# Query parts stored one by one and reloaded in 8 KB pieces, with the cross-attention bias moved off TensorE

### What is the reference?

```python
x = _layernorm(x + _L0_attn_ref(x, Wq, Wk, Wv))
x = _layernorm(x + _L0_xattn_ref(x, ctx, ctx, mask, W1, b1, W2, b2))
x = _layernorm(x + _L0_ffn_ref(x, Wg, W1, b1, Wo, bo))
...
q = (x @ Wq.T).reshape(B, S, NH, DK).transpose(0, 2, 1, 3)
k = x @ Wk.T
dist = jnp.einsum('bhqd,bkd->bhqk', q, k) * scale
...
qk = jnp.einsum('bqd,bkd->bqk', qp, kp) * scale
qk = qk + mask
```

### Which lines change?

The three query parts are stored as each becomes ready, in two transfers each (one for each half of the heads). In memory they lie as part, dimension, head, token, so that one partition's row of all 16 heads is one piece of 8 KB where it was sixteen pieces of 512 bytes. Three loads of 32 partitions replace six of 16; the first two wait for the parts 0 and 1 alone. The move of the maxima's rows (`mrows`) is issued behind the loads. In cross-attention the key bias is computed on all 128 partitions and added by GpSimd to the mask, one sequence ahead, in place of a product of depth 1 on TensorE. GpSimd issues the second half of the dispatch behind the residual sum `y1`.

```diff
+                def store_part(part, name):
+                    for c in range(DC):
+                        sp.dma_start(dram["q"][t.s2, part, :, c * P // DK:(c + 1) * P // DK].rearrange("d h s -> h d s"),
+                                     qpart[:, t.s2, part, c]).then_inc(sm[name], 16)
+
+                def load_parts(i, past):
+                    sp.dma_start(qstack[2 * i * DK:2 * (i + 1) * DK, t.s4],
+                                 dram["q"][t.s2, 0:past:past - 1].rearrange("t d h s -> t d (h s)")
+                                 ).then_inc(sm[f"q_stacked{t.s2}"], 16)
+
+                wait(sp, "q1_cast", done(t))
+                store_part(0, "q01_stored")
+                wait(sp, "q_split", 2 * t.n + 1)
+                store_part(1, "q01_stored")
+                wait(sp, "q_split", 2 * t.n + 2)
+                store_part(2, "q2_stored")
+                wait(sp, "q01_stored", done(t, 64))
+                wait(sp, "scored", done(t.back(4), UNITS))
+                load_parts(0, 2)
+                load_parts(1, 2)
+                wait(sp, "q2_stored", done(t, 32))
+                load_parts(2, 3)
             b = t.back(2)
             if active(b):
                 wait(sp, "m_copied", done(b))
                 sp.dma_start(qstack[KROWS:KROWS + MROWS, b.s4], mrows[:, b.s2]).then_inc(sm[f"m_stacked{b.s2}"], 16)
-            b = t
-            if active(b):
-                wait(sp, "q1_cast", done(b))
-                wait(sp, "q_split", done(b, 2))
-                sp.dma_start(dram["q"][b.s2].rearrange("t (c p) s -> p t c s", p=P), qpart[:, b.s2]
-                             ).then_inc(sm["q_stored"], 16)
-                wait(sp, "q_stored", done(b, 16))
-                wait(sp, "scored", done(b.back(4), UNITS))
-                for i, part in enumerate(QPART):
-                    sp.dma_start(qstack[i * DK:(i + 1) * DK, b.s4],
-                                 dram["q"][b.s2, part].rearrange("(h d) s -> d h s", d=DK)
-                                 ).then_inc(sm[f"q_stacked{b.s2}"], 16)
...
-                for c in range(QC):
-                    for k in range(2):
-                        pool.indirect_dma_start(
-                            out=dram["lists"], out_offset=bass.IndirectOffsetOnAxis(
-                                ap=slots[:, b7.s2, 2 * c + k:2 * c + k + 1], axis=0),
-                            in_=x2[:, b7.s2, c, :], in_offset=None).then_inc(sm[f"dispatched{b7.s2}"], 16)
+                dispatch(b7, 0)
...
                 pool.tensor_tensor(y1[:, b4.s2], att[:, b4.s2], xres[:, b4.s2], ALU.add).then_inc(sm["y1_ready"], 1)
-                rstd(b4, "var1_ready", mv1, vare1, nmean1, rstd1, shift1, "rstd1_ready")
+            if active(b7):
+                dispatch(b7, 1)
+            if active(b4):
+                rstd(b4, "var1_ready", mv1, vare1, nmean1, rstd1, shift1, "rstd1_ready",
+                     ("score_link", done(b4.back(2))))
...
+                pool.tensor_tensor(mask_b[:, b4.s2], mask[:, :, :],
+                                   keybias[:, bass.ds(b4.n * SC, SC)].unsqueeze(1).to_broadcast([P, QC, SC]), ALU.add
+                                   ).then_inc(sm["mask_ready"], 1)
...
-                            mm(psA[:, c * SC:(c + 1) * SC], x1t[:, b5.s2, k, c * P:(c + 1) * P],
-                               keymap[:, k, bass.ds(b5.n * SC, SC)], start=k == 0, stop=False)
-                        last = mm(psA[:, c * SC:(c + 1) * SC], ones_row[:, :], keybias[:, bass.ds(b5.n * SC, SC)],
-                                  start=False, stop=True)
+                            last = mm(psA[:, c * SC:(c + 1) * SC], x1t[:, b5.s2, k, c * P:(c + 1) * P],
+                                      keymap[:, k, bass.ds(b5.n * SC, SC)], start=k == 0, stop=k == DC - 1)
...
+                    wait(dve, "mask_ready", done(b5))
                     v.scalar_tensor_tensor(cscore[:, b5.s2], psA[:, 0:QC * SC].rearrange("p (c k) -> p c k", c=QC),
-                                           CROSS_SCALE, mask[:, :, :], ALU.mult, ALU.add).then_inc(sm["score_link"], 1)
+                                           CROSS_SCALE, mask_b[:, b5.s2], ALU.mult, ALU.add).then_inc(sm["score_link"], 1)
...
-            "q": nc.dram_tensor("q_parts", (2, 3, D, S), BF16, kind="Internal").ap(),
+            "q": nc.dram_tensor("q_parts", (2, 3, 16, D // 16, S), BF16, kind="Internal").ap(),
```

More of the change, by code:

```diff
@@ L36 @@
 GATE_EPS = 1e-9
-QPART = (0, 1, 0, 1, 0, 2)
 KROWS = 96
@@ L122, in attention @@
     mask = sb("mask", [P, QC, SC])
-    ones_row = sb("ones_row", [1, P])
+    mask_b = sb("mask_b", [P, 2, QC, SC])
     iota_e = sb("iota_e", [P, QC, E])
@@ L129, in attention @@
     uvec = sb("uvec", [P, DC])
-    c_dot_c = sb("c_dot_c", [1, 1])
+    uvec_all = sb("uvec_all", [P, DC, P])
+    cvec_all = sb("cvec_all", [P, DC, P])
+    c_dot_c = sb("c_dot_c", [P, 1])
     keymap = sb("keymap", [P, DC, B * SC])
-    keybias = sb("keybias", [1, B * SC])
+    keybias = sb("keybias", [P, B * SC])
     ksmall = sb("ksmall", [P, 2, S], BF16)
@@ L202, in attention @@
         "projections_loaded", "setup_loaded", "ctx_group_even", "ctx_group_odd", "consts_made", "wc_product", "c_product", "wc_copied", "gram_product",
-        "gram_copied", "keymap_product", "keymap_copied",
+        "gram_copied", "keymap_product", "keymap_copied", "vectors_spread", "bias_copied", "mask_ready",
         "xt_loaded0", "xt_loaded1", "xres_loaded0", "xres_loaded1", "ctxv_loaded0", "ctxv_loaded1",
-        "q_stored", "q_stacked0", "q_stacked1", "m_stacked0", "m_stacked1", "x2_stored0", "x2_stored1",
+        "q01_stored", "q2_stored", "q_stacked0", "q_stacked1", "m_stacked0", "m_stacked1", "x2_stored0", "x2_stored1",
         "dispatched0", "dispatched1",
@@ L329, in step @@
                              ).then_inc(sm[f"ctxv_loaded{b.s2}"], 16)
+            if active(t):
+                def store_part(part, name):
[18 more added lines that the diff above has]
+                load_parts(2, 3)
             b = t.back(2)
@@ L367, in _ @@
         pool.memset(one_c[:, :], 1.0)
-        pool.memset(ones_row[:, :], 1.0)
         pool.iota(iota_e[:, :, :], pattern=[[0, QC], [1, E]], base=0, channel_multiplier=0,
@@ L379, in _, with rstd @@
         pool.tensor_copy(ident_b[:, :], ident[:, :]).then_inc(sm["consts_made"], 1)
-        def rstd(b, var, mv, vare, nmean, out, shift, ready):
+        def rstd(b, var, mv, vare, nmean, out, shift, ready, more=None):
             wait(pool, var, done(b))
+            if more:
+                wait(pool, *more)
             pool.tensor_tensor(vare[:, b.s2], mv[:, b.s2, :, 1], eps_c[:, :], ALU.add)
@@ L389, in rstd, with dispatch @@
             pool.tensor_tensor(shift[:, b.s2], nmean[:, b.s2], out[:, b.s2], ALU.mult).then_inc(sm[ready], 1)
+        def dispatch(b, c):
+            for k in range(2):
+                pool.indirect_dma_start(
+                    out=dram["lists"], out_offset=bass.IndirectOffsetOnAxis(
+                        ap=slots[:, b.s2, 2 * c + k:2 * c + k + 1], axis=0),
+                    in_=x2[:, b.s2, c, :], in_offset=None).then_inc(sm[f"dispatched{b.s2}"], 16)
         def step(t):
@@ L397, in step @@
                 wait(pool, "q_rest", done(t))
-                wait(pool, "q_stored", done(t.back(2), 16))
+                wait(pool, "q01_stored", done(t.back(2), 64))
                 pool.tensor_tensor(qpart[:, t.s2, 1], qrest[:, t.s2], one_c[:, :].unsqueeze(2).to_broadcast([P, DC, S]),
@@ L403, in step @@
                 wait(pool, "q_split", 2 * t.n + 1)
+                wait(pool, "q2_stored", done(t.back(2), 32))
                 pool.tensor_tensor(qpart[:, t.s2, 2], qrest[:, t.s2], qpart[:, t.s2, 1], ALU.subtract
@@ L419, in step @@
                 pool.tensor_tensor(y1[:, b4.s2], att[:, b4.s2], xres[:, b4.s2], ALU.add).then_inc(sm["y1_ready"], 1)
-                rstd(b4, "var1_ready", mv1, vare1, nmean1, rstd1, shift1, "rstd1_ready")
+            if active(b7):
[3 more added lines that the diff above has]
+                     ("score_link", done(b4.back(2))))
+                if t.fixed and t.n == 4:
+                    wait(pool, "setup_loaded", 16 * 6)
+                    wait(pool, "bias_copied", NGROUP)
+                pool.tensor_tensor(mask_b[:, b4.s2], mask[:, :, :],
+                                   keybias[:, bass.ds(b4.n * SC, SC)].unsqueeze(1).to_broadcast([P, QC, SC]), ALU.add
+                                   ).then_inc(sm["mask_ready"], 1)
         pipeline(pool, step)
@@ L453, in fold_projections @@
                        stop=k == DC - 1)
+            pe.wait_ge(sm["vectors_spread"], 1)
             for k in range(DC):
-                last = mm(psA[0:1, 0:1], cvec[:, k:k + 1], cvec[:, k:k + 1], start=k == 0, stop=k == DC - 1)
+                last = mm(psA[:, 0:1], cvec_all[:, k, :], cvec[:, k:k + 1], start=k == 0, stop=k == DC - 1)
             last.then_inc(sm["gram_product"], 1)
             pe.wait_ge(sm["gram_copied"], 2)
```

(24 more changed lines are left out.)

### What did one profiled run look like?

The page is one execution under the profiler, slowest core; times in us unless marked ns, Lnnn a source line. Parts: engine busy times, 40 slices in busy tenths (PEclk is TensorE's granted clock), DMA queues, the critical chain, the costliest instruction groups (busy, mean ns, idle before and its releaser), DMA issues. The chain is left out here.

```text
span 1551.1 us, 32528 instructions
## 1 busy us (share of the span) xinstructions
PE 1334.0 (86%) x7796; PEld 926.6 (60%) x7797; DVE 1152.0 (74%) x3108; ACT 761.5 (49%) x1743; POOL 634.4 (41%) x987
## 2 busy tenths in 40 slices
PE   6887988998898998989988730999999999968886
PEld 4334555555555555655554420788888888858786
DVE  0455777678778778787776429788888888859998
ACT  1134666567677666776666523333233322224444
POOL 1011243344344343433433446333333333437886
PEclk8998999899999999999999855999999999989999
DMA  5444446454655646455453742344433343459995
GB/s 109 88 81 74 78 99 117 89 114 103 129 106 101 118 97 132 103 104 116 95 111 100 272 153 70 105 134 133 133 131 131 130 133 133 133 192 330 338 335 201
DMA packets 171805, 211.35 MB, mean 136 GB/s; under 512 B 20048, under 2 KB 143056, under 8 KB 167632
## 3 DMA queue, kind: packets, MB, share of 16 engines
q1 hardware_dynamic: 147808, 143.92, 39.8%
q0 software_dynamic: 17680, 55.28, 9.4%
q10 hardware_dynamic: 6240, 11.34, 2.1%
HBM read 124.81 MB, written 84.89 MB: 135 GB/s over the span
## 5 line engine op out<-in xcount | busy, mean ns | idle before, releaser
L836 DVE TENSOR_REDUCE negmax<-psS 128x2 f32<-128x512 f32 x512 | 348.8, 685 | 164.5 <-PE psS L614 151.5
L744 ACT ACTIVATE probs<-psT 128x512 f32<-128x512 f32 x512 | 303.3, 599 | 245.2 <-PE psT L624 244.2
L614 PE MATMUL psS<-kstack,qstack 96*128 96x256 bf16 x1024 | 201.0, 280 | 76.3 <-DMA qstack<-q_parts 51.1
L1313 ACT ACTIVATE sig<-hb 128x512 f32<-128x512 f32 x136 | 86.0, 633 | 287.0 <-DVE hb L1396 287.0
L624 PE MATMUL psT<-qstack,kstack 99*128 99x512 bf16 x512 | 199.6, 391 | 5.1 <-ACT probs L744 5.1
L614 PEld LDWEIGHTS psS<-kstack,qstack 96*128 96x128 bf16 x1024 | 88.4, 104 | 140.1 <-DVE negmax L836 65.3
L1193 POOL DMA_INDIRECT g_rows<-g,slot x136 | 135.1, 994 | 70.5 <-issue 67.3
L510 PE MATMUL psO<-probs,vaug 128*32 128x512 f32 x1024 | 148.9, 656 | 0.9 <-ACT probs L744 0.8
L412 POOL DMA_INDIRECT lists<-x,slots x128 | 126.2, 986 | 38.4 <-issue 34.5
L1407 DVE SCALAR_TENSOR_TENSOR g<-g,xe,sig 128x512 f32<-128x512 f32 x136 | 102.3, 752 | 27.1 <-DVE g L1403 14.7
L1234 PE MATMUL psHb<-w_hi,xet_hi 128*128 x272 | 119.0, 437 | 0.0
(11 more groups left out here) (201 smaller groups left out, 3039.6 us busy)
## 6 DMA issues: line engine op xcount, KB each, us to landing
rows<-g_rows SPq DMA_DIRECT2D x32, 1024.0 KB, 8.3
qstack<-q_parts SPq DMA_DIRECT2D x192, 128.0 KB, 4.6
xe<-lists SPq DMA_DIRECT2D x136, 133.0 KB, 2.1
q_parts<-qpart SPq DMA_DIRECT2D x32, 384.0 KB, 2.8
sums<-x SPq DMA_DIRECT2D x32, 264.0 KB, 2.2
x2in<-sums SPq DMA_DIRECT2D x32, 264.0 KB, 4.9
xt<-in_x_t SPq DMA_DIRECT2D x32, 256.0 KB, 5.8
xres<-in_x SPq DMA_DIRECT2D x32, 256.0 KB, 3.1
```

The costliest lines, as they stand in the source:

```text
L614: last = mm(psS[:, u % 2, hh * S:(hh + 1) * S], qstack[0:KROWS, b1.s4, 2 * hp + hh, c * P:(c + 1) * P], kstack[0:KROWS, b1.s4, :], start=T ...
L744: nc.scalar.activation(probs[:, u % PT, :], psT[:, u % 2, :], ACT.Exp, scale=SELF_SCALE).then_inc(sm["exp_done"], 1)
L836: v.tensor_reduce(negmax[:, b1.s2, 2 * hp:2 * hp + 2, c], psS[:, u % 2, :].rearrange("p (h k) -> p h k", h=2), AX.X, ALU.max, negate=True) ...
```

### How long did it take before?

| what | us |
| --- | --- |
| median of 3 runs (1535.4 to 1542.97) | 1539.8 |
| the profiled execution's own time | 1552.83 |
| its span | 1551.1 |
| TensorE (PE) busy | 1334.0 |
| VectorE (DVE) busy | 1152.0 |
| ScalarE (ACT) busy | 761.5 |
| GpSimd (POOL) busy | 634.4 |

### What happened to the run time?

The kernel now needs 2.6% less time.

| | before | after |
| --- | --- | --- |
| median of 10 runs each, us | 1543.27 | 1503.65 |
| ratio, 95% interval | | 0.9743 (0.971 to 0.9775) |
| span of the profiled execution, us | 1551.1 | 1502.1 |
| PE busy, us | 1334.0 | 1288.0 |
| DVE busy, us | 1152.0 | 1140.7 |

The kernel became faster by 39.6 us. In the two profiled executions the spans differ by 49.0 us. From the first to the thirtieth store of a sequence's rows 692.3 us became 649.0, and the first store came 6 us earlier (191.09 for 197.06); behind them, in the experts, nothing changed. An ordinary step of the pipeline takes 22.1 us where it took 23.3 to 24.0.

What follows compares the result with a forecast made beforehand. TensorE was taken as the attention pipeline's fullest engine, standing still for the query parts at nearly every step's start. Wait 40, clock 12 and bias 7, less 5 for VectorE, gave 54 us: 1486 us, range 1452 to 1520.

Steps and rivals of the forecast that it cites:

- The wait for the query parts: TensorE's wait at the start of nearly every attention step: about 53 us over the pipeline, three quarters counted as gain, 40 us.
- The reason given for it: Storing parts as they are cast and letting two of three loads go before the last part lands makes loads issue earlier.
- the forecast of some 3 us: The loads of the query parts are issued some 3 us earlier in the step shown, at about 505.5.
- No longer in large pieces: The loads of the query parts take no longer in large pieces, so they land well before they are needed.
- The way to a slower kernel that the prediction named: Slow loads of 32 pieces of 8 KB bring query parts 1 us later in 32 steps: about 1572 us.
- The bias products: Two products on TensorE, 0.48 us in each step, 15 us over 32 steps; half on the path, 7 us gained.
- The 5 us that the prediction took off for VectorE: VectorE, busy 157.09 us of 200 and running in a fixed order, takes back 5 us of the gain.
- The clock: TensorE's lower clock after idling loses 6 us in 200, some 24 over the pipeline; half comes back, 12 us.

### Why was the prediction right, and which term was wrong?

The prediction gave 1486 us with a range of 1452 to 1520; the median was 1503.65, in the range, with a gain of 39.6 us where 54 were forecast.

**The main cause.** The gain comes from SyncE's order of issue. SyncE works off its list in order, and in the kernel before a small move of the rows of maxima (`mrows`), which had to wait for ScalarE until 504.83 in the step shown, stood ahead of the store of the query parts, which were ready at 502.82. Putting that one move behind the loads, in the kernel before and with nothing else changed, took 1505.18 us where the kernel before took 1549.21 beside it, a ratio of 0.9693 (0.9639 to 0.9747); the whole change came to 0.9743 (0.971 to 0.9775). The opposite edit, the whole change with that move put back ahead of the stores, took 1676.03 us, ratio 1.0834; part of that loss comes from the slower reload told below.

**The wait for the query parts, counted as 40 us: right in its mechanism, a little large.** The prediction said that TensorE's wait at the start of a step would shrink from 2.39 us to what the split of the keys leaves, 1.9 us less. It shrank to 0.70 us, and the trace names the keys' split there: 14.2 us, and 1.5 for the query parts, in 570 us of trace, where the query parts had cost 40.8 in 600. Over 780 us that is 21 us left of 53, so by these rows the wait gave some 32 us (an estimate) and not 40. Ordinary steps fell from about 23.6 to 22.1 us. The query path without the bias and dispatch parts took 1503.86 us, ratio 0.9713, which is 45 us less than the 1549.21 of the kernel before.

**The reason given for it: only half right.** The prediction laid the earlier loads to the stores part by part and to two loads that need not wait for the last part. It did not see that the store already stood ready behind another transfer, and that this alone was enough: with the move of the maxima's rows put last, one store and six loads in 512 byte pieces, the loads went out 3.0 us earlier in the step and TensorE waited 0.61 us, for the keys. In the whole change they go out 4.1 us earlier, and the 1.1 us more brought no further gain. That the forecast of some 3 us came so close is in part luck, since the cause was another.

**"No longer in large pieces": wrong, and hidden.** The prediction expected the reload in 8 KB pieces to take no longer than the old one. In the whole change with the move of the maxima's rows put back ahead of the stores, it took 10.37 us from the first load to TensorE's start; with the query path alone changed, 11.28 us in a step in which TensorE waited for it; in the kernel before, 8.81 us. While TensorE waited for it in the first of these, the DMA share was 0.11 to 0.12 at 46 to 49 GB/s, two engines of sixteen. The way to a slower kernel that the prediction named, a load in large pieces that lands more slowly, is thus real; the changed kernel escapes it because its loads go out 4.1 us earlier in the step, and not by much: 10.37 us behind the first load at 543.92 is 554.29 (an estimate), and TensorE's next step starts at 554.94. Cutting each load in two, so that its outermost dimension has 16 entries and not 2, brought 60 us back in the kernel with the move put back (1676.03 to 1616.41 us). The Trainium skill, in "DMA: Bandwidth & Descriptors", section "Why a DMA increments its semaphore by 16 and not by 1", says that a transfer runs on the largest number of engines up to 16 that divides the slowest dimension of both its sides. By that rule the load over two parts runs on two engines, and the share of 0.12 agrees.

**The bias products, counted as 7 us: the step of the sum that failed.** The 0.48 us of each step that TensorE no longer spends were to count by half. With the bias and the dispatch changed and nothing else, the kernel took 1557.04 us, ratio 1.0042 (1.0011 to 1.0072), so the term is zero or a small loss; the two parts were not run apart. It brought nothing on top of the query path either: 0.9743 for the whole change, 0.9713 without the two parts, with intervals that overlap. TensorE spends the freed time ahead of the transposes of `x2`: with the bias and the dispatch changed its products wait there 22.6 us in 600 for ScalarE's `x2`, and its weight loads, in the same moments, 30.5 us for VectorE's read of the bank. In the kernel before the weight loads waited 5.7 us there in all, and with only the query path changed the products wait 3.9 us in 570. The 5 us that the prediction took off for VectorE no run separates.

**The clock, counted as 12 us: it came back, but not in the stretch it was read from.** From 450 to 650 us, where the prediction read a loss of 6 us, the granted clock is 0.97 before and 0.96 after. It rose in the other stretches of the pipeline (from 0.96 to 0.97 between 250 and 450 us), by the windows before and after:

```profile
40.00:250.00 210.00, 180.26 (x971) 95.65 (x970) 131.30 (x332) 102.07 (x232) 42.08 (x63) 0.92 0.48 90
...
650.00:850.00 200.00, 181.65 (x1185) 108.25 (x1177) 149.73 (x511) 137.10 (x335) 78.84 (x121) 0.94 0.50 103
```

```profile
40.00:250.00 210.00, 181.46 (x1049) 101.76 (x1047) 139.47 (x360) 111.03 (x254) 50.62 (x74) 0.97 0.35 96
250.00:450.00 200.00, 180.57 (x1243) 111.97 (x1241) 163.91 (x549) 145.50 (x356) 92.26 (x142) 0.97 0.41 115
...
650.00:800.00 150.00, 133.11 (x926) 79.41 (x923) 119.74 (x419) 111.51 (x275) 67.42 (x106) 0.99 0.38 110
```

By the prediction's own reckoning, length times what the clock lacks to 1.00, the kernel before loses some 43 us from 40 to 850 us and the kernel after some 22 from 40 to 800: an estimate of about 20 us back, from clocks that are rounded to 0.01 and as if all of it lay on the path. The repeated runs point the same way, with a mean granted clock of 0.928 to 0.940 in the kernel before and 0.939 to 0.951 in the kernel after. That the clock falls behind the idling, as the prediction said, fits the step that it showed: the clock fell while TensorE idled for the query parts, since it averages 0.83 from 515 to 518 us, and TensorE was idle from 515.20 to 517.59. Had the clock held at 1.00 until 517.59 and then been 0.50, the average would be 0.93:

```profile
515.00:518.00 3.00, 0.61 (x4) 0.25 (x3) 2.74 (x12) 1.93 (x4) 0.91 (x2) 0.83 0.71 103
```

No run separates the clock from the wait, since both went with the same move, so how the gain divides between them stays open.

### What carries over to other kernels?

When a transfer lands late, look first at when it could have been issued and what stands ahead of it in its engine's list: a short transfer with a late wait holds up everything behind it. Before a transfer is reshaped, read its outermost dimension and the DMA share while it runs; fewer, larger pieces can land more slowly, as here, where two engines of sixteen carried them. Time freed on the fullest engine counts only if the next wait on it does not end at the same moment as before.

### What did the runs show of the hardware that was not expected?

**Piece size hardly moved the rate.** The reload into 16 partitions a time ran at 131 GB/s in pieces of 8 KB (share 0.95, in the change with the move of the maxima's rows put back and its loads cut in two) and at 118 to 124 GB/s in pieces of 512 bytes (share about 1.25, in the kernel before), by windows that count all transfers of the core. A window of the kernel before:

```profile
489.00:490.00 1.00, 1.00 (x9) 0.58 (x4) 0.94 (x5) 0.96 (x3) 0.00 (x0) 1.00 1.24 119
```

The Trainium skill, "SBUF — State Buffer", section "Door 1: The DMA port swizzle", says that the rate depends on how many of 16 ports the partitions reach; 16 partitions in a row reach four, for which it gives about 109 GB/s at most. The measured rates lie somewhat above that, and no run here changed the number of partitions with the number of engines fixed, so it is not shown that the ports set them.

**Where TensorE waits longer, the clock adds to it.** In the change with the move of the maxima's rows put back and its loads cut in two, TensorE idled 3.01 us in the step shown and then ran at 0.50; the steps were 27.1 to 27.5 us, 3.6 us above the ordinary ones of the kernel before. There some idles of about 2 us leave the clock at 1.00 (windows from 440 to 500 us), while the one of 2.39 us ahead of 517.59 left it at 0.50 from 518 to 521, in a step of 26.9 us.

**About every fourth step is longer.** After the change most steps take 22.1 us and the one where the loop of four steps turns takes 25 to 30 us. The timeline of the kernel after shows VectorE idle there for nothing that the profile names, and TensorE behind it:

```profile
491.88 0.19 DVE L877 TENSOR_TENSOR chosen<-hot,place 128x32 f32<-128x32 f32 x1 [1.66 <-issue]
...
492.75 0.39 PE L641 MATMUL psS<-kstack,qstack 96*128 96x256 bf16 x2 [2.39 <-DVE negmax L869]
```

The kernel before has such an idle of VectorE too, in the step from 517.59:

```profile
519.41 0.69 DVE L836 TENSOR_REDUCE negmax<-psS 128x2 f32<-128x512 f32 x1 [1.61 <-issue]
```

What holds VectorE at the turn was not tried.
